# Softmax division moved from the residual blocks into the attentions

### What is the reference?

```python
x = x + attn_a(layernorm(x))      # x: 16 x 1024 x 256 f32; 16 heads of 16, causal
x = x + ffn(layernorm(x))         # x @ W4 + bias + (x @ a) @ b, W4 quantised to int4
x = x + attn_b(layernorm(x))      # rotary, 4 key/value heads for 16 query heads, not causal
x = x + ffn(layernorm(x))

# each attention, per batch row and head
attn = softmax(q @ k.T * scale)   # 1024 x 1024
out = concat_heads(attn @ v) @ W_out
```

### What does the change do?

The residual stages no longer load sums, invert, spread or divide; they load attention rows that are divided already, two tiles ahead, with a semaphore for each of four buffers. In an attention each group's sums are now gathered out of its result tile by one transfer to 128 x 32, VectorE inverts them in the course of a later group's maxima, one transfer stores the reciprocals, one brings them back spread over 128 partitions, GpSimd multiplies the whole result tile, and one transfer stores it two groups later. There are four result tiles in place of two. Values are placed beside their ones a group later than before. A few semaphores are merged.

```diff
@@ -543,12 +543,13 @@
                 rounds(body, 3)
 
 
-def residual_phase(nc, tag, w, const, x_in, x_out, attended, recip_scr, out_w, project=None):
-
-
-
-
-    RECIP, DIVIDE, ATTEND, FFN = range(4)
-    RECIP, DIVIDE, ATTEND, FFN = range(4)
+def residual_phase(nc, tag, w, const, x_in, x_out, attended, out_w, project=None):
+
+
+
+
+    ATTEND, FFN = range(2)
+    AHEAD = 2
     MULTIPLY = FFN if project else FFN + 1
...
@@ -568,8 +569,7 @@
         sems = lambda name: [sem(f"{name}{k}") for k in range(2)]
 
         x_tile = four("x_tile", [P, SUB, E])
-        sums, recip = four("sums", [P, BANK // 8]), four("recip", [P, BANK // 8])
-        att, recip_wide = four("att", [P, EC, BANK]), four("recip_wide", [P, EC, BANK])
+        att = four("att", [P, EC, BANK])
         x1, x2 = four("x1_", [P, SUB, E]), two("x2_", [P, SUB, E])
         norms = {"a": two("norm_a", [P, SUB, E])}
         if project:
...
@@ -617,41 +616,16 @@
             def _(sp):
                 def load(t, r, k):
                     b, half, row = rows_of(t, r, k)
-                    cols = slice(half * BANK, (half + 1) * BANK)
-                    wait(sp, recip_ready, t - 1)
-                    apart(sp, const["spare"])
-                    rows = attended[bass.ds(b * NG * P, NG * P), cols]
-                    sp.dma_start(sums[k][:, :], rows.rearrange("(h r) (c t) -> h r c t", r=32, c=8)[:, D, :, :])\
-                        .then_inc(loaded[k % 2], 16)
                     wait(sp, y_att_ready, t - 3)
                     apart(sp, const["spare"])
                     for c in range(EC):
-                        src = attended[bass.ds((b * NG + 2 * c) * P, 2 * P), cols]
-                        sp.dma_start(att[k][:, c, :], src.rearrange("(h r) t -> h r t", r=32)[:, 0:D, :])\
-                            .then_inc(loaded[k % 2], 16)
+                        src = attended[bass.ds((b * NG + 2 * c) * P, 2 * P), half * BANK:(half + 1) * BANK]
+                        sp.dma_start(att[k][:, c, :], src.rearrange("(h r) t -> h r t", r=2 * D)[:, 0:D, :])\
+                            .then_inc(loaded[k], 16)
                     wait(sp, x1_ready, t - 3)
                     apart(sp, const["spare"])
                     sp.dma_start(x_tile[k][:, :, :], x_in[bass.ds(row, BANK), :].rearrange("(s p) e -> p s e", p=P))\
-                        .then_inc(loaded[k % 2], 16)
-
-                def store_recip(t, r, k):
-                    b, half, row = rows_of(t, r, k)
-                    sp.wait_ge(recip_ready, t + 1)
-                    apart(sp, const["spare"])
-                    sp.dma_start(recip_scr[bass.ds(b * H, H), half * BANK:(half + 1) * BANK]
-                                 .rearrange("h (c t) -> h c t", c=8), recip[k][:, :]).then_inc(recip_stored, 16)
-
-                def spread_recip(t, r, k):
-                    b, half, row = rows_of(t, r, k)
-                    wait(sp, att_ready, t - 1)
-                    apart(sp, const["spare"])
-                    sp.wait_ge(recip_stored, 16 * (t + 1))
-                    apart(sp, const["spare"])
-                    for c in range(EC):
-                        src = recip_scr[bass.ds(b * H + 8 * c, 8), half * BANK:(half + 1) * BANK]
-                        sp.dma_start(recip_wide[k][:, c, :],
-                                     src.rearrange("h (a t) -> h a t", a=1).broadcast_to([8, D, BANK]))\
-                            .then_inc(wide_loaded[k % 2], 16)
+                        .then_inc(loaded[k], 16)
 
                 def store_x(t, r, k):
                     b, half, row = rows_of(t, r, k)
...
@@ -678,17 +652,14 @@
                                  .rearrange("(g p) x -> p g x", p=P), v_tile[:, :, :, :].rearrange("p g s v -> p g (s v)"))\
                         .then_inc(v_stored, 16)
 
-                load(0, 0, 0)
+                for t in range(AHEAD):
+                    load(t, t // 4, t % 4)
 
                 def body(i, n, u):
-                    ahead, recips = tile_at(i, n, u, RECIP - 1), tile_at(i, n, u, RECIP)
+                    ahead = tile_at(i, n, u, ATTEND - AHEAD)
                     multiply, rotate = tile_at(i, n, u, MULTIPLY), tile_at(i, n, u, ROTATE)
-                    if recips:
-                        store_recip(*recips)
                     if ahead:
                         load(*ahead)
-                    if recips:
-                        spread_recip(*recips)
                     if project and rotate:
                         store_v(*rotate)
                         store_part(0, *rotate)
...
@@ -735,7 +706,7 @@
                     turn(norms["a"][k % 2], flip_f_ready)
 
                 def out_projection(t, r, k):
-                    pe.wait_ge(att_ready, t + 1)
+                    pe.wait_ge(loaded[k], (EC + 1) * 16 * (r + 1))
                     wait(pe, x1_ready, t)
                     rows_times(y_att, att[k], out_w, y_att_ready)
...
@@ -873,13 +844,6 @@
 
             @block.gpsimd
             def _(pool):
-                def divide(t, r, k):
-
-                    wait(pool, offset_ready["a"], t)
-                    pool.wait_ge(wide_loaded[k % 2], 16 * EC * (2 * r + k // 2 + 1))
-                    nc.gpsimd.tensor_tensor(att[k][:, :, :], att[k][:, :, :], recip_wide[k][:, :, :], ALU.mult)\
-                        .then_inc(att_ready, 1)
-
                 def add_bias(t, r, k):
                     pool.wait_ge(x1_ready, t + 1)
                     wait(pool, x2_ready, t - 1)
...
@@ -914,24 +875,19 @@
 
             @block.vector
             def _(dve):
-                def reciprocals(t, r, k):
-                    dve.wait_ge(loaded[k % 2], 16 * (EC + 2) * (2 * r + k // 2 + 1))
-                    wait(dve, recip_stored, 16 * (t - 3))
-                    nc.vector.reciprocal(recip[k][:, :], sums[k][:, :]).then_inc(recip_ready, 1)
-
                 def spread_of(m, src, t, r, k):
                     for s in range(SUB):
                         nc.vector.bn_stats(stats[m][:, s, :], src[:, s, :]).then_inc(stats_done[m], 1)
                     for s in range(SUB):
-                        dve.wait_ge(stats_done[m], SUB * t + s + 1)
+                        dve.wait_ge(stats_done[m], (SUB + 1) * t + s + 1)
                         apart(dve, const["spare"])
                         nc.vector.bn_aggr(moments[m][:, s, :], stats[m][:, s, :]).then_inc(moments_done[m], 1)
 
                 def scale_and_offset(m, t, r, k):
                     wait(dve, norm_ready[m], t)
                     dve.wait_ge(std_ready[m], t + 1)
-                    nc.vector.reciprocal(rstd[m][:, :], std[m][:, :]).then_inc(rstd_done[m], 1)
-                    dve.wait_ge(rstd_done[m], t + 1)
+                    nc.vector.reciprocal(rstd[m][:, :], std[m][:, :]).then_inc(stats_done[m], 1)
+                    dve.wait_ge(stats_done[m], (SUB + 1) * (t + 1))
                     nc.vector.scalar_tensor_tensor(offset[m][:, :], moments[m][:, :, 0], -1.0, rstd[m][:, :],
                                                    ALU.mult, ALU.mult).then_inc(offset_ready[m], 1)
 
...
@@ -1047,6 +1001,8 @@
     ND = sum(len(tiles) for tiles in DIAGONAL)
     HEAD_START = U // 2
     TURN_AFTER = U // 6
+    RECIP_AFTER = U // 4
+    RECIPS = 1
     SLOTS = NB * PAIRS
 
 
...
@@ -1085,7 +1041,9 @@
         v_in = [sb(f"v_in{g}", [P, NT, KH, D]) for g in range(NG)]
         v_ones = [sb(f"v_ones{g}", [P, NT, KH, 2 * D]) for g in range(NG)]
         probs = [sb(f"probs{k}", [P, G, BANK]) for k in range(NB_BUF)]
-        out_tile = [sb(f"out_tile{k}", [P, T]) for k in range(2)]
+        out_tile = [sb(f"out_tile{k}", [P, T]) for k in range(NG)]
+        sums, recip_wide = sb("sums", [P, T // 32]), sb("recip_wide", [P, T])
+        recip = sb("recip", [P, T // 32])
         bank_max = [sb(f"bank_max{k}", [P, 2, 2, PAIRS, NT]) for k in range(2)]
         row_max = [sb(f"row_max{k}", [P, 2, PAIRS, NT]) for k in range(2)]
         row_shift = sb("row_shift", [P, G * NT])
...
@@ -1143,30 +1103,56 @@
                                 "o jj (i a r) -> o (jj i) a r", a=4, r=32)[:, :, a, :]
                             sp.dma_start(dst, max_turned[g % 2][32 * a:32 * a + 32, k, :]).then_inc(max_loaded[g], 16)
 
-                def store(b, g):
-                    group = b * NG + g
+                def load_sums(group):
+
+                    out = out_tile[group % NG]
                     sp.wait_ge(out_copied, HALVES * (group + 1) + 1)
+                    wait(sp, recip_ready, RECIPS * group)
                     apart(sp, const["spare"])
-                    sp.dma_start(out_scr[bass.ds(group * P, P), :], out_tile[g % 2][:, :])\
-                        .then_inc(out_stored[g % 2], 16)
+                    sp.dma_start(sums[:, :], out[D:P:2 * D, :].rearrange("j (a c) -> j a c", c=32))\
+                        .then_inc(sums_loaded, 16)
+
+                def spread_recip(group):
+
+                    rows = recip_scr[bass.ds(group * G, G), :]
```

(105 more changed lines are left out.)

### What does the profiler show before the change?

How to read it: one execution, slowest core, us unless ns; L and a number is a source line. 1 busy time by engine, 2 the same in 40 slices (tenths; PEclk the granted TensorE clock), 3 DMA queues, 4 the chain that set the end, 5 groups by cost and what they waited for, 6 DMA issues and landing times. The chain is left out here.

```text
span 5320.1 us, 125582 instructions
## 1 busy us (share of the span) xinstructions
PE 4826.4 (91%) x46168; PEld 1762.4 (33%) x46168; DVE 4719.9 (89%) x9072; ACT 4199.1 (79%) x8044; POOL 1248.4 (23%) x2879
## 2 busy tenths in 40 slices
PE   7978898888888969997899999999999999999587
PEld 4632222222222226774122222222222222222466
DVE  7879999999999948998999999999999999997244
ACT  3538888888888865664699999999999999999333
POOL 0004444344344436776000000000000000000244
PEclk8979999999999989998899999999999999999899
DMA  5742222222222226664011101111110111110465
GB/s 174 244 141 66 70 62 68 68 62 73 62 65 71 62 61 202 200 200 116 23 31 36 37 29 37 29 37 33 33 38 29 37 30 36 38 29 23 144 211 172
DMA packets 364375, 422.41 MB, mean 79 GB/s; under 512 B 113456, under 2 KB 258384, under 8 KB 363760
## 3 DMA queue, kind: packets, MB, share of 16 engines
q1 hardware_dynamic: 363760, 414.38, 26.6%
HBM read 233.73 MB, written 178.26 MB: 77 GB/s over the span
## 5 line engine op out<-in xcount | busy, mean ns | idle before, releaser
L1415 DVE TENSOR_REDUCE b_bank_max<-b_scores 128x2 f32<-128x1024 f32 x2048 | 2339.1, 1218 | 38.8 <-PE b_scores L1257 38.6
L1363 ACT ACTIVATE b_probs<-b_scores_t 128x512 f32<-128x512 f32 x4096 | 2226.7, 597 | 164.0 <-PE b_scores_t L1270 79.3
L1363 ACT ACTIVATE a_probs<-a_scores_t 128x512 f32<-128x512 f32 (+1 forms) x2560 | 1284.1, 555 | 292.4 <-PE a_scores_t L1270 266.8
L1288 PE MATMUL b_out_acc<-b_probs,b_v_ones 128*32 128x256 f32 x16384 | 1309.2, 391 | 45.8 <-issue 24.1
L1409 DVE CUSTOM_DVE_ANT_0 a_added<-a_scores,hide 128x128 bf16<-128x128 f32 (+3 forms) x2048 | 910.1, 487 | 92.8 <-PE a_scores L1257 72.8
L1257 PE MATMUL b_scores<-b_k_ops,b_q_ops 48*128 48x512 f16 x4096 | 793.1, 384 | 44.4 <-DVE b_bank_max L1415 26.1
L1270 PE MATMUL b_scores_t<-b_q_ops,b_k_ops 50*128 50x512 f16 x4096 | 801.0, 387 | 17.0 <-ACT b_probs L1363 14.2
L1288 PE MATMUL a_out_acc<-a_probs,a_v_ones 128*32 128x256 f32 (+1 forms) x10240 | 763.5, 370 | 2.1 <-ACT a_out_tile L1346 2.1
L1206 POOL TENSOR_SCALAR_AFFINE_SELECT a_probs<-a_probs 128x128 f32<-128x128 f32 x2048 | 556.6, 292 | 607.7 <-ACT a_probs L1363 598.1
L1257 PE MATMUL a_scores<-a_k_ops,a_q_ops 48*128 48x512 f16 (+3 forms) x3072 | 521.0, 336 | 129.8 <-DVE a_bank_max L1415 55.1
L1415 DVE TENSOR_REDUCE a_bank_max<-a_scores 128x2 f32<-128x1024 f32 x512 | 624.4, 1219 | 10.7 <-PE a_scores L1257 1.9
(11 more groups left out here) (159 smaller groups left out, 4045.4 us busy)
## 6 DMA issues: line engine op xcount, KB each, us to landing
t_x_tile<-in_x SPq DMA_DIRECT2D x64, 512.0 KB, 4.2
attended_a<-a_out_tile SPq DMA_DIRECT2D x64, 512.0 KB, 3.8
attended_b<-b_out_tile SPq DMA_DIRECT2D x64, 512.0 KB, 2.7
a_q_ops<-q_parts_a SPq DMA_DIRECT2D x384, 64.0 KB, 2.7
a_k_ops<-k_parts_a SPq DMA_DIRECT2D x384, 64.0 KB, 2.8
b_q_ops<-q_parts_b SPq DMA_DIRECT2D x384, 64.0 KB, 2.2
q_parts_a<-t_part SPq DMA_DIRECT2D x128, 128.0 KB, 3.4
k_parts_a<-t_part SPq DMA_DIRECT2D x128, 128.0 KB, 2.7
```

Source lines behind the costliest of these rows:

```text
L1288: mm = nc.tensor.matmul(out_acc[32 * j:32 * j + 32, to:to + queries], v_ones[g][:, i, j % KH, :], probs[(g * NB + n) % NB_BUF][:, j, at:at ...
L1363: nc.scalar.activation(probs[(g * NB + n) % NB_BUF][:, j, 0:WIDTH[n]], scores_t[(G * NB * g + x) % ST][:, 0:WIDTH[n]], ACT.Exp, scale=unsc ...
L1415: ins = nc.vector.tensor_reduce(dst, bank[:, :, 0:hi - lo], AX.X, ALU.max)
```

### How fast was the old version?

| what | value |
|---|---|
| time, median of 3 (range) | 5321.46 us (5320.57 to 5321.76) |
| profiled execution's own time | 5321.78 us |
| its span | 5320.1 us |
| PE / DVE / ACT / POOL busy in the span | 91% / 89% / 79% / 23% |
| attention b, 2700 to 4950 us: PE / DVE / ACT / POOL busy of 2250 us | 2184.63 / 2163.47 / 2146.16 / 60.31 us |
| attention a, 900 to 2280 us cut with part of t2: PE / DVE / ACT / POOL busy of 1380 us | 1228.76 / 1227.79 / 1076.70 / 634.51 us |
| t2: first load of attention rows, first output projection | 1965.1 us, 1989.3 us |
| t3: first load of attention rows, first output projection | 4948.9 us, 4973.0 us |
| t3, 4950 to 5320 us: PE / DVE busy, granted clock, DMA share | 269.51 / 162.10 of 370 us, 0.93, 0.62 |

### What was expected?

The last stage was taken as bound by a loop through several engines, the attentions by nearly full VectorE and TensorE. Sum: 5321 - 56 - 10 - 12 + 27 = 5270 us, range 5244 to 5297.

### What happened to the run time?

Faster: a run takes 1.7% less time than it did.

The kernel after takes 5231.10 us, median of 4 runs (5228.32 to 5233.26), beside 5321.61 us before (4 runs, 5320.57 to 5327.84): a ratio of 0.983, 95% interval 0.981 to 0.984, or 90 us less. The forecast was 5270 us, 5244 to 5297. The profiled execution took 5228.32 us, its span is 5226.6 us.

A forecast was written before the change was run, and what follows sets the result against it.

The forecast's parts named there:

- The loop sets the last stage, and TensorE takes over at about 8.3 us per tile, 56 us saved: Last stage: without the division, tiles go from 10.05 us to TensorE's bound of about 8.3, saving 56 us over thirty-two tiles.
- Only the division was named as the bound: Last stage: GpSimd's division starts every 10.05 us in a loop through several engines; without it TensorE becomes the bound.
- The attentions pay 27 us for a reciprocal on a nearly full VectorE: Both attentions: a reciprocal of about 0.3 us is mostly exposed, costing 15 us in the second and 12 in the first.
- the forecast's slower case: Attentions: division delays GpSimd's masking and slows VectorE, 0.7 us per group; nothing won between attentions; 5343 us, slower chance 0.05.
- GpSimd has room for the divisions: Attentions: the divisions there are on GpSimd, which has room; no cost of its own was counted in the sum.
- The starts, 18 us less, against 12 us more at the ends of the attentions: Both residual stages: first load to projection from 24 to about 6 us, attention ends about 12 longer; net 12 us saved.
- Between the attentions TensorE stops the gain at 10 us, 0.3 us in each tile: Stage between attentions, 14.6 us per tile: VectorE loses work, but TensorE at 90% or more limits the saving to 10 us.
- the two large steps: Last stage saving 56 us without the division, and both attentions paying 27 us together for the reciprocal.
- the small ones: Savings of 10 us in the stage between the attentions and net 12 us at stage starts and attention ends.

### Why was the prediction wrong on size and right on direction?

The main cause of the measured gain is the last residual stage. There 32 tiles had gone round a loop: GpSimd's division, TensorE's projection, VectorE's add and statistics, the layer-norm offset, the next division, every 10.05 us, with TensorE idle for 2.00 us in each; now TensorE runs without a gap at 7.78 us per tile, and the stage accounts for 83.8 of the 93.5 us by which the profiled span is shorter. With a multiplication by ones put back into the same place, GpSimd's parts in their old order and no transfer added, the pitch was 10.05 us again and the time 5311.58 us against 5231.10: 80 us, nearly the whole gain.

Point by point:

- *The loop sets the last stage, and TensorE takes over at about 8.3 us per tile, 56 us saved.* This is the first of the two steps that failed: the mechanism was right, the term mis-sized, 83.8 us where 56 were forecast. The three durations 3.72, 1.04 and 3.62 us were added and then trimmed by a tenth of a us; but the passes overlap, and their starts lie 3.45, 0.88 and 3.45 us apart: 7.78 us. From 10.05 us that is 70 us over the 31 intervals. The other 13 us come mostly from tiles that were not at the steady pitch: three in the kernel before took 11.7 us, because a projection took 5.41 us in place of 3.72 at a lower granted clock, and its first three took 11.4 to 12.6 us; after, the granted clock of the steady stretch is 1.00 where it was 0.95.
- *Only the division was named as the bound.* A second loop stood close behind it: VectorE's reciprocal of the sums, the load of the next tile, its reciprocal. With the old division merely freed of its wait for the offset, the kernel before took 5309.45 us, 11 us less, and GpSimd then waited 204.5 us in that stage for the spread reciprocals. And with the new kernel's loads one tile ahead in place of two it took 5300.51 us, 69 us more. So the gain needs both parts, the division out of the stage and the loads early, and either undone gives most of it back. The forecast credited the gain of both without having seen the second; that the change freed it too was luck for the forecast.
- *The attentions pay 27 us for a reciprocal on a nearly full VectorE.* This is the other step that failed, in its mechanism too: the attentions took 1582.5 and 2376.7 us, against 1581.7 and 2378.1, so neither these 27 us came nor the 0.7 us per group of the forecast's slower case. Without the reciprocals they took 1584.9 and 2377.1 us, so one costs nothing; three more of them cost 30.5 and 17.1 us, so it took up room that was nearly used up. Busy shares of 96% for VectorE and 97% for TensorE did not say who set the pace. In attention b ScalarE, at 95% by the same count the least busy of the three, comes round with its half group of exponentials and a copy every 18.49 us in both traces, with gaps of 0.64 us at most in the stretch looked at, 3000 to 3080 us. No run tested which engine sets the pace. Where the room came from can be read: a reciprocal moves VectorE's next start by 0.26 us, while its idle time per group of 37 us shrank from 0.42 to 0.27 us and its 32 reductions per group from 1218 to 1214 ns each, 0.13 us together.
- *GpSimd has room for the divisions.* True only with a part of the change that the forecast passed over. With the values placed beside their ones a group earlier, as before, attention a took 1636.9 us, 54 us more than with the whole change, with GpSimd waiting 290.1 us in 1200 for the load of the values: beside the transfers added there it lands after 8.3 us (median), where it was 3.1 in the kernel before, and it is issued 1.5 us nearer to its use. Placed a group later, the load has time, and the wait is gone.
- *The starts, 18 us less, against 12 us more at the ends of the attentions.* First load to first projection fell from 24 to 7.9 and 9.1 us, a little less than said, and the end of an attention grew by a little more than the 12 us, in a from 6.3 to 20.5 us from the last exponential to that first load; net 2.6 us for both, not 12.
- *Between the attentions TensorE stops the gain at 10 us, 0.3 us in each tile.* TensorE did stop it, but at nothing per tile: from 2050 to 2350 us it was busy for all 300 us before and after, and the projections start 14.78 us apart in both. Of the 6.2 us gained, 5.8 lie in one early tile, 20.60 us long before with a wait of TensorE for ScalarE in it, and 14.78 after. Loads one tile ahead in place of two left that stage within 1.3 us.

The errors of the two large steps point the same way, 28 us each; the small ones gave 13 back.

The Trainium skill, "Perfetto Trace Analysis", section "Optimization Strategy", says to look for the gaps on the engine in question and for the semaphore behind each. By that rule the 2.00 us gap of TensorE in every tile, put down to the division, was what to remove, and the trace agrees; the gap's length alone, without the overlap of the passes, gives 62 of the 84 us (31 times 2.00).

### What carries over to other kernels?

Where no engine is full, look for loops: an operation in a chain that comes back to itself, tile after tile, costs its whole duration, on however idle an engine, as the 2.35 us division did here in a tile that fell from 10.05 to 7.78 us. Before crediting the removal, look for the next loop behind it and free that too, as here the loads; and take the new pitch from the distances between starts, not from a sum of durations that overlap. When transfers are moved into a busy stage, the old ones may land late there, as the load of the values did here: give their consumers more time.

### What was not expected of the hardware?

- TensorE's clock. In the last stage before, with 2.00 us of idle in every 10.05 us tile, the granted clock was 0.95 on average from 4975 to 5200 us, 1.00 (2.4 GHz) in most tiles and at the lower level, 1.2 GHz, for a time in some, where a projection took 5.41 us in place of 3.72. With a multiplication and a bias addition both put into that loop of the new kernel, 4.29 us of idle in nearly every tile, it was 0.84 over the same stretch and every projection took 5.1 us or more. With no idle time it stayed at 1.00.
- VectorE beside GpSimd. With the kernel before's division freed of its wait for the offset, a 128 x 4 offset that takes 0.16 us alone took 1.49 us from 5128.23 us on, when the division ran beside it, started at 5127.36 us for 2.34 us: it ended at 5129.72, with the division. The Trainium skill, "SBUF — State Buffer", section "Summary: rules for kernel authors", says that a VectorE operation with two inputs in SBUF and a GpSimd operation that reads there exclude each other, the later one waiting until the first is done; the trace agrees.
- Transfers. In attention a the DMA share rose from 0.24 to 0.44 only, and yet the store of a group landed after 9.5 us in place of 3.8 and the values' load after 8.8 in place of 3.1. How they queue was not tried.
